# Two attention layers and a routed MLP on one Trainium2 core: places in a hand-written slot order moved, filler matmuls added, one weight load issued later

## The chip, the cores and the metric

The kernel is written in Bass for one core of one Trainium2 chip. Five engines run instruction streams of their own and meet only at semaphores: TensorE (PE, with the weight load PEld beside it), VectorE (DVE), ScalarE (ACT), GpSimd (POOL) and SyncE (SP, which issues DMAs). The metric is the device time of one execution in microseconds (us); lower is better.

## The reference

Four sequences of 512 tokens with 128 features go through a global and a local attention layer (16 query heads on 4 key heads of size 8; the local one sees 32 tokens back), a layer norm, a router that picks 2 of 8 experts for each token, the experts, and a last layer norm.

```python
def attn(x):                      # per sequence
    x = x + global_latent_attn(rmsnorm(x, norm1_w), ...)   # rope, q/k norm, causal softmax
    x = x + local_gqa_attn(rmsnorm(x, norm2_w), ...)       # the same, window of 32
    return x
def ffn(x):
    probs = softmax(x @ router_w.T); topk_p, topk_i = top_k(probs, 2)
    for e in range(8):
        mask = (topk_i == e).any(-1)
        mean_w = (normalised topk_p where chosen).sum() / max(mask.sum(), 1)
        h = silu(x @ gate_w[e].T) * (x @ up_w[e].T)
        out += mask * (h @ down_w[e].T) * mean_w
    return out
x = layernorm(x + attn(x)); x = layernorm(x + ffn(x))
```

## The kernel before

**Attention part.** The four sequences b = 0 to 3 ("first" to "fourth") are written as b = 2*it + u: buffers and semaphores exist twice (u = 0, 1). The work that sets the pace is a list of 56 "quads" of scores: ten for each sequence in the global layer (l = 0), two in the local one (l = 1). `TIMELINE` lays them out over 60 places; each place is two **slots**, so slots n run from 0 to 119. In each slot PE computes one half quad of scores into one of two banks of `ps_s` (`score`, lines 590 to 609), ACT takes its exponential (`exponential`, L913), and two places later PE multiplies by the values into one of two banks of `ps_o` (`value`, L630 for l = 0, L638 for l = 1). In the last slots there are places with no quad.

Everything else is hung on the slots by tables of numbers, one tuple per sequence. Each engine walks the slots in order and, behind the slot's own work, calls the pieces whose number is n, always in the order `second_layer` (b = 0 to 3), `first_layer`, `finish`, `route`. The engines don't reorder: a piece that waits holds up all that stands behind it on its engine.

- `FIRST[b]`: projections of the global layer, rotation and mean squares on DVE (L1083 to L1098), root and split into f16 terms (L1072 to L1114), turning of queries (L562) and keys (L572) on PE, copies of both (`copy_heads`, L1137, L1139, and ACT L895).
- `SECOND[b]`: the two outputs of the global layer are copied from `ps_o` (`copy_global`, L1144; index 0 and 1), turned (L656), normalised (`normalise`, L1153, L1155; index 1), turned back (L667), projected (L675) and added (`residual1`, L1166); then the local layer's projections, with rotation at index 5, root at 6, queries turned at 7, keys at 8.
- `FINISH[b]`: outputs of the local layer copied by ACT (L907), turned on PE and normalised on DVE (index 2), turned back on PE and copied by ACT (index 3), projected on PE and added on DVE with the layer norm's sums (`residual2`, L1174 to L1187; index 4); root on ACT (L921, L923) and the normalised result x1 on DVE (`first_result`, L1072 to L1074, L1196, L1198; index 5).
- `ROUTE[b]`: x1 turned (L683), router logits (L691), two winners chosen on DVE (`choose`, L1216 to L1227), ranks of the tokens counted on PE (`ranks`, L701), turned into places on DVE (`take_ranks`, `place`, L1232 to L1247). POOL then scatters the sequence's rows to DRAM with eight indirect DMAs (L500), each of 128 rows.

`ps_w` has two banks that all these pieces share. `Lease.wait_free` makes PE wait until the last reader of the bank is through. `ranks` uses bank 1, as `project_outputs` does.

**Expert part.** Once all ranks are known, DVE computes for 39 tiles of 128 rows the expert (`te_sb`) and the first row (`row_sb`), and then each expert's mean weight, which needs one small matmul (L803). SP loads the gate and up weights of each tile (512 KB, L421) and its rows (L424); rows may be loaded only when all scatters have landed. PE turns a tile (L833, L809), multiplies by gate and up (L818, 8 f32 products of two passes each) and by down (L827). POOL scatters the results (L511), and the last layer norm and the stores follow.

`keep_awake(times)` (L718) issues that many 128x128 f16 matmuls into `ps_s` that nobody reads, and waits for them; it is called once, ahead of the first scores, with `AWAKE` = 130.

## Time and profile before

| what | us |
|---|---|
| median of 3 runs | 409.25 (408.68, 409.25, 411.4) |
| the profiled execution | 406.79 |
| its span, first to last instruction | 405.0 |
| PE busy in it | 306.1 (76%) |
| DVE, ACT, POOL busy | 203.4, 179.6, 77.3 |

The span is what the views of the trace cover; the 1.8 us between it and the execution's own time lie around it. The attention part takes the span up to about 252 us, the experts run from 269 to 382, and the last norm and stores take the rest.

### The profile page before, as it was taken

To read this page: it belongs to the slowest core of one execution; us is meant where nothing else is said; L and a number is where in the kernel's file an instruction comes from. 1 tells how busy PE (TensorE), PEld (TensorE's weight loads), DVE (VectorE), ACT (ScalarE), POOL (GpSimd) and SP (SyncE) were. 2 spreads that over 40 slices of the span, in tenths; PEclk is the share of its full clock that TensorE was granted. 3 is DMA by queue.
4 is the path that set the end of the run, shared out by engine and by line. 5 is a ranking of instruction groups with operands and counts; after the bars stand their busy time and mean duration, and the time that the engine had idled before them with its cause. 6 is when DMAs were issued, how large, how long until landed. Compare 5 with 4: busy or idle time off the path is not lost.

```text
span 405.0 us, 9290 instructions
## 1 busy us (share of the span) xinstructions
PE 306.1 (76%) x3145; PEld 222.1 (55%) x3146; DVE 203.4 (50%) x647; ACT 179.6 (44%) x285; POOL 77.3 (19%) x100
## 2 busy tenths in 40 slices
PE   3789988886988689977845933059999999999700
PEld 3743435434454245534434522059999999999600
DVE  1844166544529642592476485824434434343345
ACT  2177876857666567772331502013232323323205
POOL 8000000000000007000043017602232323333300
PEclk9968999999899989995995865559999999999955
DMA  6999995000000001000000001356677767777163
GB/s 157 274 246 243 200 216 99 0 2 2 2 2 2 2 2 49 8 1 2 2 27 29 2 1 54 103 175 176 232 237 224 238 218 253 223 232 245 36 214 104
DMA packets 39599, 45.88 MB, mean 113 GB/s; under 512 B 3472, under 2 KB 32704, under 8 KB 39440
## 3 DMA queue, kind: packets, MB, share of 16 engines
q1 hardware_dynamic: 36640, 38.06, 36.3%
q0 software_dynamic: 2640, 7.29, 5.3%
q8 instruction: 20, 0.33, 0.3%
q10 hardware_dynamic: 288, 0.11, 0.1%
q14 instruction: 11, 0.09, 0.1%
HBM read 30.25 MB, written 15.20 MB: 112 GB/s over the span
## 4 chain that ended last, share of the span: by engine, by line
PE 35%; DVE 8%; DMA 3%; POOL 3%; ACT 3%; issue 2%; ACTq 0%; DVEq 0%; POOLq 0%; SPq 0%
PE ps_s L818 18%; PE ps_w L827 9%; POOL routed_rows L500 3%; PE ps_s L600 1%; PE ps_w L691 1%; DMA routed_rows<-x,slot 1%; PE ps_w L809 1%; PE ps_w L675 1%; DMA v<-expert_rows 1%; ACT x_in L1035 1%; PE ps_o L630 1%; DVE x L1198 1%; PE ps_s L609 1%; DVE stats L1426 1%; DMA expert_rows<-probs,idu 1%
## 5 line engine op out<-in xcount | busy, mean ns | idle before, releaser
L913 ACT ACTIVATE probs<-ps_s 128x1024 f32<-128x1024 f32 x96 | 95.4, 1022 | 45.2 <-PE ps_s L595 25.6
L818 PE MATMUL ps_s<-by_sin,staged 128*128 128x128 f32 x624 | 77.7, 279 | 0.0
L818 PEld LDWEIGHTS ps_s<-by_sin,staged 128*128 128x128 f32 x624 | 74.5, 196 | 0.0
L500 POOL DMA_INDIRECT routed_rows<-x,slot x32 | 31.2, 976 | 212.5 <-DVE slot L1247 133.5
L511 POOL DMA_INDIRECT expert_rows<-probs,idu x39 | 37.3, 957 | 85.1 <-DVE idu L1384 71.4
L1380 DVE TENSOR_TENSOR probs<-probs,ps_s 128x512 f32<-128x512 f32 x39 | 26.8, 687 | 53.2 <-PE ps_s L818 53.2
L1002 ACT ACTIVATE probs<-ps_s 128x512 f32<-128x512 f32 x39 | 23.3, 597 | 61.6 <-PE ps_s L818 61.6
L630 PE MATMUL ps_o<-probs,v 128*32 128x256 f32 (+3 forms) x512 | 45.5, 463 | 0.0
L827 PE MATMUL ps_w<-mlp_down_sb,probs 128*128 x312 | 42.4, 279 | 0.8 <-DVE probs L1390 0.7
L827 PEld LDWEIGHTS ps_w<-mlp_down_sb,probs 128*128 128x128 f32 x312 | 37.9, 192 | 2.3 <-issue 1.5
L590 PE MATMUL ps_s<-qT,kT 32*128 32x512 f16 (+3 forms) x256 | 32.8, 315 | 4.7 <-ACT probs L913 4.0
L595 PE MATMUL ps_s<-window_sb,half_sb 128*128 128x128 f16 x256 | 29.1, 228 | 0.0
L590 PEld LDWEIGHTS ps_s<-qT,kT 32*128 32x128 f16 x256 | 8.6, 93 | 31.1 <-issue 15.7
L1083 DVE TENSOR_TENSOR by_cos<-raw,rope_sb 128x640 f32<-128x640 f32 x8 | 6.6, 825 | 37.8 <-ACT raw L881 37.8
L595 PEld LDWEIGHTS ps_s<-window_sb,half_sb 128*128 128x128 f16 x256 | 14.8, 99 | 18.9 <-issue 18.9
L1008 ACT COPY by_sin<-ps_w 128x128 f32<-128x128 f32 x39 | 10.3, 265 | 33.1 <-PE ps_w L833 17.5
L1390 DVE SCALAR_TENSOR_TENSOR probs<-ps_w,mean_w,by_cos 128x128 f32<-128x128 f32 x39 | 13.7, 350 | 16.2 <-PE ps_w L827 16.2
L562 PE MATMUL ps_w<-half_sb,qk 128*128 128x128 f16 x128 | 10.0, 234 | 10.8 <-DVE qk L1114 5.1
L547 PE MATMUL ps_w<-wqkv,xT 128*128 128x192 f32 x64 | 15.0, 388 | 2.9 <-DMA xT<-in_x_feat 2.2
L895 ACT COPY qT<-ps_w 128x1024 f16<-128x1024 f16 x8 | 8.1, 1011 | 18.0 <-PE ps_w L562 18.0
L630 PEld LDWEIGHTS ps_o<-probs,v 128*32 128x32 f32 x512 | 12.2, 112 | 5.7 <-issue 0.4
L562 PEld LDWEIGHTS ps_w<-half_sb,qk 128*128 128x128 f16 x128 | 8.3, 104 | 12.1 <-issue 8.7
(188 smaller groups left out, 392.0 us busy)
## 6 DMA issues: line engine op xcount, KB each, us to landing
staged<-in_experts SPq DMA_DIRECT2D x39, 512.0 KB, 3.4
routed_rows<-pad_rows SPq DMA_DIRECT2D x8, 1139.0 KB, 19.0
by_cos<-routed_rows SPq DMA_DIRECT2D x39, 67.0 KB, 2.7
mlp_down_sb<-in_down_t POOLq DMA_DIRECT2D x1, 2048.0 KB, 14.8
v<-expert_rows SPq DMA_DIRECT2D x4, 512.0 KB, 5.8
x_in<-in_x_tok SPq DMA_DIRECT2D x4, 256.0 KB, 4.6
xT<-in_x_feat SPq DMA_DIRECT2D x4, 256.0 KB, 6.5
out<-x_in SPq DMA_DIRECT2D x4, 256.0 KB, 2.3
```

What stands on the lines that cost most here:

```text
L500: nc.gpsimd.indirect_dma_start(rows, bass.IndirectOffsetOnAxis(ap=slot[u][:, k, t:t + 1], axis=0), x1[it * HALVES + u][:, t, :], None).the ...
L511: nc.gpsimd.indirect_dma_start(parts, bass.IndirectOffsetOnAxis(ap=idu[n][:, 0:1], axis=0), ys[n], None).then_inc(placed[n], 16)
L547: last = nc.tensor.matmul(ps_w[:, n, 256 * t:256 * t + QKV], (xT[0][HALVES * it + u], xT[1][u])[l][:, P * tile:P * tile + P], wqkv[:, l, : ...
L562: last = nc.tensor.transpose(bank[:, 256 * c + P * t:256 * c + P * t + P], flat[:, 2 * n + t, P * c:P * c + P], eye16)
L590: nc.tensor.matmul(ps_s[:, n % 2, 512 * h + off:512 * h + off + width], kT[0][u][rows_j, PAD + P * kt:PAD + P * kt + P], qT[0][u][rows_j, ...
L595: last = nc.tensor.matmul(ps_s[:, n % 2, 512 * h + off:512 * h + off + P], eye16, window_sb[:, P:2 * P], start=False, stop=True, skip_grou ...
L630: last = nc.tensor.matmul(ps_o[32 * j:32 * j + HW, bank, P * kt:S], v1[u][:, kt, j, c % 2, :], probs[(2 * q + j // 2) % PN][:, col:col + w ...
L818: last = nc.tensor.matmul(ps_s[:, turn % 2, col:col + P], staged[turn][:, col:col + P], xsT[turn % 2], start=True, stop=True)
L827: last = nc.tensor.matmul(ps_w[:, 1, 0:D], hid[n][:, P * f:P * f + P], mlp_down_sb[:, bass.ds(e * (FC * D) + f * D, D)], start=(f == 0), s ...
L913: nc.scalar.activation(probs[n % PN][:, :], ps_s[:, n % 2, :], ACT.Exp, scale=SCALE).then_inc(exped.sem, 1)
L1002: nc.scalar.activation(sg[n], ps_s[:, n, 0:F], ACT.Silu).then_inc(silu_ready, 1)
L1380: nc.vector.tensor_tensor(hid[n], sg[n], ps_s[:, n, F:2 * F], ALU.mult).then_inc(hid_ready, 1)
```

## The change

Six edits, all in tables, in a bank number and in the order of a load. No arithmetic changes.

1. `AWAKE` goes from 130 to 165 filler matmuls; `BURSTS` adds 60 in slot 97 and 40 in slot 98, and `LAST_BURST` adds 60 behind the point at which the tile tables are ready, ahead of L803.
2. `copy_global` of the second half gets a table of its own, `COPIED`. For the first and the fourth sequence the number is the one it had; for the second it is 44 and not 48 (ahead of the rotation of the fourth sequence's first layer in the same slot), for the third 68 and not 72.
3. `FINISH` gets one more index: `residual2` has its own (5), behind `project_outputs` on PE (4), and the root and `first_result` have 6. For the first sequence they go to slots 61 (turned back), 63 (projected, residual) and 66 (result); for the second to 87, 87 and 89, behind the third's keys at 86 and 87. For the fourth the residual goes from 110 to 111.
4. `ROUTE`: the first sequence's logits go from 67 to 68, the second's from 88 to 90 (x1 turned) and 92 (logits); the third's `take_ranks` and `place` from 111 to 110.
5. `RANKS_BANK`: the ranks of the first and the third sequence use bank 0 of `ps_w`.
6. SP issues the weight load of tile 1 behind the row loads of tiles 0 and 1, and not ahead of the wait for the scatters.

```diff
-            for n in range(2):
-                load_experts(expert_of(n), n)
+            load_experts(expert_of(0), 0)
             firsts = [row_of(n) for n in range(2)]
             for u in range(HALVES):
                 sp.wait_ge(scattered[u].sem, scattered[u].per * PASSES)
             for n in range(2):
                 load_tile(firsts[n], n)
+            load_experts(expert_of(1), 1)
...
-                w[1].wait_free(pe)
+                bank = RANKS_BANK[HALVES * it + u]
+                w[bank].wait_free(pe)
...
-                    if n == steps[5]:
+                    if n == steps[6]:
                         guess_norm(it, u)
...
+                    if n == COPIED[b]:
+                        copy_global(it, u, 1)
                     if n == steps[1]:
-                        copy_global(it, u, 1)
                         normalise(chain, it, 0, u)
...
-                    if n == steps[4]:
+                    if n == steps[5]:
                         residual2(chain, it, u)
-                    if n == steps[5]:
+                    if n == steps[6]:
                         first_result(chain, it, u)
...
-AWAKE = 130
+AWAKE = 165
-FINISH = {0: (46, 48, 58, 60, 61, 64), 1: (70, 72, 78, 80, 81, 84), 2: (93, 95, 97, 98, 101, 103), 3: (105, 107, 108, 109, 110, 112)}
-ROUTE = {0: (67, 67, 67, 70, 70, 71), 1: (88, 88, 93, 95, 95, 97), 2: (106, 107, 109, 110, 111, 114), 3: (113, 113, 114, 115, 115, 117)}
-BURSTS = {}
-LAST_BURST = 0
+COPIED = {0: 24, 1: 44, 2: 68, 3: 92}
+FINISH = {0: (46, 48, 58, 61, 63, 63, 66), 1: (70, 72, 78, 80, 87, 87, 89), 2: (93, 95, 97, 98, 101, 101, 103), 3: (105, 107, 108, 109, 110, 111, 112)}
+ROUTE = {0: (68, 68, 68, 70, 70, 71), 1: (90, 92, 93, 95, 95, 97), 2: (106, 107, 109, 110, 110, 114), 3: (113, 113, 114, 115, 115, 117)}
+RANKS_BANK = (0, 1, 0, 1)
+BURSTS = {97: 60, 98: 40}
+LAST_BURST = 60
```

The diff adds four lines above some of the code, so lines of the changed kernel are higher by one to four than those named here.

DVE around slot 44, before: the copies of the third sequence's turned queries and keys, the rotation and mean squares of the fourth's first layer, then the copy of the second sequence's outputs out of `ps_o`.

```order
L1139 COPY kT_0<-ps_w 128x512
L1083 TENSOR_TENSOR by_cos<-raw,rope_sb 128x640
L1084 TENSOR_TENSOR by_sin<-raw,rope_sb 128x640
L1086 TENSOR_TENSOR rot<-by_cos,by_sin 128x80x4
L1087 TENSOR_TENSOR rot<-by_sin,by_cos 128x80x4
L1091 TENSOR_REDUCE ms<-xsq 128x4
L1092 TENSOR_REDUCE ms<-sq 128x4x20
L1094 TENSOR_SCALAR ms<-ms 128x4
L1097 TENSOR_SCALAR t_b<-ms 128x4
L1098 SCALAR_TENSOR_TENSOR ms<-ms,t_b 128x4x20
L1144 COPY o_sb_1<-ps_o 128x512
L1153 RECIPROCAL rden<-ps_w 128x32
```

The same place in the changed kernel:

```order
L1140 COPY kT_0<-ps_w 128x512
L1145 COPY o_sb_1<-ps_o 128x512
L1084 TENSOR_TENSOR by_cos<-raw,rope_sb 128x640
L1085 TENSOR_TENSOR by_sin<-raw,rope_sb 128x640
L1087 TENSOR_TENSOR rot<-by_cos,by_sin 128x80x4
```

The copy of `o_sb_1` moved ahead of nine instructions.

DVE in slots 83 to 88, before: the copy of the fourth sequence's first outputs, the second sequence's `first_result`, then the third's queries and keys (`qT_0`, `kT_0`). The second's `residual2` stands further up, between the third's mean squares and its root.

```order
L1132 COPY v_0<-v_0 32x12x8
L1144 COPY o_sb_0<-ps_o 128x512
L1072 SCALAR_TENSOR_TENSOR t_a<-ln_s 128x4
L1073 TENSOR_TENSOR t_b<-t_a,ln_s 128x4
L1074 SCALAR_TENSOR_TENSOR ln_s<-t_b,ln_s 128x4
L1196 COPY x_1<-ids_sb 128x4x4
L1198 TENSOR_SCALAR x_1<-z,ln_s 128x128 x4
L1137 COPY qT_0<-ps_w 128x4x256
L1139 COPY kT_0<-ps_w 128x512
```

The same place in the changed kernel:

```order
L1133 COPY v_0<-v_0 32x12x8
L1145 COPY o_sb_0<-ps_o 128x512
L1138 COPY qT_0<-ps_w 128x4x256
L1140 COPY kT_0<-ps_w 128x512
L1175 TENSOR_TENSOR z<-ps_w,x_both 128x512
L1178 BN_STATS stats<-z 128x6 x4
```

Queries and keys now come first; the whole of `residual2` and `first_result` stands behind them.

PE in slots 97 to 102, in the changed kernel: the turning of the third sequence's local outputs (L656), of its normalised outputs (L667), the fourth's queries and keys. Before, the rows are the same without the two of L719.

```order
L656 MATMUL ps_w<-eye_sb,o_sb_1 128x128 x4
L719 MATMUL ps_s<-half_sb 128x128 x60
L667 MATMUL ps_w<-eye_sb,on 128x2x64 x4
L719 MATMUL ps_s<-half_sb 128x128 x40
L562 MATMUL ps_w<-half_sb,qk_1 128x128 x16
L572 MATMUL ps_w<-half_sb,qk_1 128x128 x4
```

The fillers stand on either side of L667.

## Rows read from the trace of the kernel before

**Rows 1.** Windows: us, busy us (count) of PE, PEld, DVE, ACT, POOL, granted clock, DMA share, GB/s.

```profile
20.60:27.00 6.40, 5.59 (x27) 3.41 (x25) 1.22 (x3) 3.99 (x6) 0.00 (x0) 0.50 1.27 179
...
180.80:194.20 13.40, 10.79 (x78) 4.60 (x74) 3.33 (x12) 3.88 (x5) 0.00 (x0) 0.50 0.01 2
211.40:225.00 13.60, 7.96 (x53) 5.19 (x54) 10.26 (x35) 2.99 (x5) 4.16 (x5) 0.50 0.08 26
...
272.80:380.00 107.20, 107.12 (x947) 105.83 (x946) 43.98 (x113) 33.08 (x76) 35.32 (x37) 1.00 0.68 219
```

**Rows 2.** Timeline of the start: start us, us, engine, line, operation, [idle before <-releaser].

```profile
9.54 7.65 PE L718 MATMUL ps_s<-half_sb 128*128 128x128 f16 x130
...
19.58 1.30 PE L562 MATMUL ps_w<-half_sb,qk 128*128 128x128 f16 x16 [2.39 <-DVE qk L1114]
...
23.02 2.87 PE L547 MATMUL ps_w<-wqkv,xT 128*128 128x192 f32 x8
...
118.96 1.52 PE L547 MATMUL ps_w<-wqkv,xT 128*128 128x192 f32 x8
```

**Rows 3.** Timeline, slots 44 to 49.

```profile
95.61 0.82 DVE L1083 TENSOR_TENSOR by_cos<-raw,rope_sb 128x640 f32<-128x640 f32 x1 [8.82 <-ACT raw L881]
...
100.14 0.69 DVE L1144 COPY o_sb<-ps_o 128x512 f32<-128x512 f32 x1
...
100.98 1.08 PE L638 MATMUL ps_o<-probs,v 128*32 128x128 f32 x32 [3.01 <-DVE o_sb L1144]
...
102.61 1.91 PE L656 MATMUL ps_w<-eye_sb,o_sb 128*128 128x128 f32 x8
```

**Rows 4.** Timeline, slots 60 to 71.

```profile
134.04 0.62 PE L562 MATMUL ps_w<-half_sb,qk 128*128 128x128 f16 x8 [2.21 <-DVE z L1174]
...
137.68 0.59 PE L600 MATMUL ps_s<-half_sb,window_sb 128*128 128x512 f16 x2 [0.72 <-DVE kT L1139]
...
152.00 1.08 PE L638 MATMUL ps_o<-probs,v 128*32 128x128 f32 x32 [1.47 <-DVE o_sb L1144]
```

**Rows 5.** Timeline, slots 82 to 92.

```profile
172.67 0.69 DVE L1174 TENSOR_TENSOR z<-ps_w,x_both 128x512 f32<-128x512 f32 x1
...
173.16 0.27 ACT L890 ACTIVATE inv<-inv 128x84 f32<-128x84 f32 x1
...
175.20 0.24 DVE L1072 SCALAR_TENSOR_TENSOR t_a<-inv,ms 128x84 f32<-128x84 f32 x1
...
183.05 0.69 DVE L1137 COPY qT<-ps_w 128x1024 f16<-128x1024 f16 x1
...
185.12 1.01 PE L600 MATMUL ps_s<-half_sb,window_sb 128*128 128x512 f16 x2 [0.72 <-DVE kT L1139]
...
197.62 1.09 PE L656 MATMUL ps_w<-eye_sb,o_sb 128*128 128x128 f32 x8 [0.88 <-DVE o_sb L1144]
```

**Rows 6.** Timeline, from slot 97 to the tile tables: PE, DVE, POOL.

```profile
213.78 1.12 PE L667 MATMUL ps_w<-eye_sb,on 128*128 128x128 f32 x4 [5.75 <-DVE on L1161]
...
237.07 0.69 DVE L1174 TENSOR_TENSOR z<-ps_w,x_both 128x512 f32<-128x512 f32 x1 [0.44 <-PE ps_w L675]
...
241.63 0.96 POOL L500 DMA_INDIRECT routed_rows<-x,slot  x1 [24.85 <-issue]
...
251.29 0.17 DVE L1247 CAST slot<-r_s 128x8 uint32<-128x8 f32 x1
...
252.26 0.96 POOL L500 DMA_INDIRECT routed_rows<-x,slot  x1 [0.84 <-issue]
...
258.47 0.18 DVE L1365 CAST te_sb<-c_r 128x39 int32<-128x39 f32 x1
```

**Rows 7.** The chain that ended last, around the first tile: start us, us, what.

```profile
269.37 5.29 PE ps_s L818 x32
...
278.45 1.79 PE ps_s L818 x16
```

**Rows 8.** The indirect scatters of L500, from their issue.

```profile
DMA to landing us min/median/max: 2.3/2.3/4.6
```

6 lines of the change are left out of this document (3 added, 3 removed).

## The prediction

> **What bounds the kernel now.** I read the page's busy shares first, then the granted clock in windows, then the waits in the timeline. In the expert part PE is busy for 107.1 of 107.2 us at full clock [rows 1], and the change touches nothing inside that loop, so what can be won lies ahead of the first tile. There each piece hangs on the slot order of all engines: when PE has to stand, everything behind it slides by that time, and a wait removed pulls all the rest forward. So I look for the places where PE stands and at what each leaves behind. It leaves two things: the wait, and a lower clock. The granted clock is at one of two levels, 2.4 GHz (1.00 in the rows) or 1.2 GHz (0.50) [rows 1]; the long falls at 180.8 and 211.4 us last 13.4 and 13.6 us [rows 1]. At the low level the same eight matmuls of L547 take 2.87 us in place of 1.52 [rows 2].
>
> **The start: 35 more fillers.** 130 fillers take 7.65 us [rows 2], 58.8 ns each, so 165 end at 9.54 + 9.71 = 19.25 us. PE's next work waits for VectorE and starts at 19.58 [rows 2]: the fillers fit under that wait (cover left: 0.3 us; each 10 fillers beyond it would cost 0.6 us). What they fill is the 2.39 us in which PE stood, after which the clock was low from 20.6 to 27.0 us with PE busy for 5.6 of 6.4 us [rows 1, 2]. If that stretch runs at full clock, L547 gives 1.35 us and the turnings of queries and keys and the first scores about 0.8 us by the same ratio: 2.1 us. Bounds: 1.0 us (L547 alone, partly hidden by ScalarE's exponentials) and 3.0 us (about half of 5.6).
>
> **The second sequence's output copy at slot 44.** VectorE sat idle for 8.82 us ahead of the rotation [rows 3] and then did nine instructions before the copy at 100.14, for which PE waited 3.01 us with its values [rows 3]. Ahead of the rotation the copy costs nothing there: its source is complete two slots earlier than the projection that the rotation waits for. PE's wait goes, 3.0 us. Behind it the turning of outputs took 1.91 us where the same work takes 1.09 at full clock [rows 3, 5], so up to 0.8 us more, minus what VectorE (0.7 us less ahead of its normalisation) can't follow: 3.5 us, bounds 2.7 and 4.0. Late next are the exponentials of the same slots, which were through.
>
> **The first sequence's residual, and the third's copy (slots 58 to 72).** PE's wait for the normalised outputs moves behind one more slot of scores and values, and the 2.21 us wait of the queries' second half for `residual2` (they share a bank) goes [rows 4]. But the queries themselves wait for VectorE's split, which nothing moves, so PE stands there instead for about 2.4 us. Keys then follow at 134.0 instead of 136.6, the projection takes its 1.16 us behind them, and the score at 137.68 starts at about 135.6: 2.0 us. The residual, 2.5 us of VectorE, and the root two slots later now come after that, so x1 is ready about 0.9 us later than before and PE stands at its turning: about 1 us is left of the 2. At slot 71 PE no longer waits 1.47 us for `o_sb` [rows 4], since the copy went ahead of the router's chain. Sum about 2.0 us; bounds 0.9 (the second gain hidden) and 2.6.
>
> **The second sequence's residual (slots 81 to 92).** This is the largest term. Before, `residual2` stood from 172.67 to 175.20 ahead of the third's root, whose guess ScalarE had ready at 173.43: 1.8 us late. `first_result` then stood ahead of the third's queries (copy at 183.05) for another 1.9 us [rows 5]. Both go behind the keys. I carry 1.9 to the split and 3.9 to the keys; the projection of 1.16 us now sits behind the keys, so the score at 185.12 [rows 5] starts at about 181.6: 3.5 us. Its price comes at slot 90: the residual starts at 181.7 and takes 2.5 us, the root waits for slot 89's exponential, x1 is ready at about 186.9 and PE stands 1.6 us. The logits' wait for ScalarE's copy goes, as they stand two slots later. From the score to the turning of outputs at 197.62 [rows 5] I count 8.8 us instead of 12.5, if PE works at full clock; before, it was at 1.2 GHz for the first 9.1 us of that, busy for 10.8 of 13.4 us [rows 1]. Full clock: 7.0 us for the whole place; the low clock again: 3.5. The rows that are nearest are those at full clock, since VectorE's split comes 1.9 us sooner and so shortens PE's stand ahead of the fall; but new stands come, and I take 6.0.
>
> **Fillers in slots 97 and 98.** PE stood 5.75 us for the third's normalised outputs [rows 6]; the clock was low from 211.4 to 225.0 [rows 1]. 60 fillers take 3.5 us, 40 take 2.4, and both fit into those stands (5.75 us before L667, about 2.7 behind it), so they delay nothing; without that cover they would cost 5.9 us. They leave gaps of about 2.2 and 0.8 us. If the clock stays high, the turnings, one projection of 1.9 us and two scores give back about 2.1 us; if it falls in the gap, nothing. I take 1.0.
>
> **The third's places ahead of the fourth's residual.** This edit I expect to lose. GpSimd's scatter of the third's rows starts earlier (241.63 before, about 239.4 now), but the fourth's scatter started at 252.26, 0.8 us behind VectorE's slots (251.29 to 251.46), with GpSimd free 0.84 us before it [rows 6]: VectorE sets it. Its chain starts with the residual at 237.07 [rows 6]; now `take_ranks` and `place`, 1.2 us, stand first. Before, a part of them ran beside ScalarE's root: +0.8 us (bounds 0 and 1.3). The free bank 0 lets the ranks run at all before the residual; without it PE and VectorE would wait for each other.
>
> **One weight load behind the rows.** The slowest scatter took 4.6 us from issue to landing, where the median is 2.3 [rows 8]; it is the last one, issued while two loads of 512 KB were in flight. With one, I expect it to land 1.8 us sooner, bounds 1.0 and 2.2, and the first tile with it. Tile 1's weights are then issued about 1.5 us behind the rows and take 3.4 us; they are needed when the first tile's products are through, 1.8 to 3.5 us after these start, so they are just in time.
>
> **Fillers ahead of the first tile.** They start when the tables are ready, at about 258.7 [rows 6], and take 3.5 us, or at the low clock twice that, 7.1 us: up to 265.8, about 1 us behind the time at which the mean weights' matmul ran, whose result is needed only when the first tile is weighed. Cost 0, 0.5 at most if the rows land before the fillers end. The first 32 matmuls took 5.29 us [rows 7]; at the loop's pace of 1.79 for 16 they take 3.6 [rows 7], so 1.7 us are to be had if the clock is still high when the rows land. PE stands for 1 to 3 us between; I take 0 and keep 1.7 for the range.
>
> **The sum.** 2.1 + 3.5 + 2.0 + 6.0 + 1.0 - 0.8 + 1.8 = 15.6 us. The profiled execution took 406.79 (span 405.0), so its like would take 391.2. It lies 2.5 below the median of 409.25, so I forecast 393.7, rounded to **394**. All upper bounds (3.0 + 4.0 + 2.6 + 7.0 + 2.1 - 0 + 2.2 + 1.7 = 22.6) give 387; all lower (1.0 + 2.7 + 0.9 + 3.5 + 0 - 1.3 + 1.0 = 7.8) give 401.
>
> **The clock as a rival.** Before, the stands of 2.39 and 3.01 us were each followed by slow matmuls [rows 2, 3], and the changed kernel will still have stands of 1 to 2.4 us at five places. The Trainium skill ("TensorE: Matmul & The Clock Gate", the section on what is actually happening) says that the activity monitor runs free of the kernel, so that the point of a change of clock shifts from run to run. No single profile can show that. By that rule the falls come at other places in other runs, and the gain at each is a share, not all.
>
> **Rivals.** (1) The clock stays high wherever the fillers and moves close a gap: 387 to 390; for it speaks that all long stands but two are shortened, against it the five that are left. Chance 0.15. (2) The falls wander: the long fall of 13.4 us comes back behind the stand at slot 90 and the one at 211 stays: the terms of 6.0 and 1.0 become 3.5 and 0, the start 1.0: 398 to 401. Chance 0.2; the page's rule is this case. (3) The slots' pace is that of ScalarE's exponentials, which swallows the start's and slot 44's gain before slot 80: 5.6 us less, 399.3, with (2) up to 404. Against it, PE and not ScalarE was the one that stood. Chance 0.08. (4) The moves do not take effect: two of four copies keep their slot, and if the moved ones were never late, only fillers and load remain, 2.1 + 1.0 + 1.8: 404.5. The waits of 3.01 and 1.47 us on `o_sb` speak against it. Chance 0.06. (5) Slower: the moved residuals make x1 late, PE stands at its turning in slots 68 and 90, and each stand is followed by a fall of 13.4 us, in which work busy for 10.8 us costs about 5.4. Against 15.6 us of gains it decides from the third such new fall on (16.2 us): about 410, and with a fourth 415. Of the two old falls of that size one came ahead of L667 in a stand of 5.75 us [rows 1, 6]; the new ones are shorter. Chance 0.03.
>
> **How the numbers follow.** My forecast, 390 to 398, has 0.48. A change of less than 1% (4.1 us) is what a measurement of this kernel can't tell from none. Faster by over 1% is below 405.2: the forecast, (1), (2), (3) and 0.01 of (4), which lies at the border, 0.92; within 1% is the rest of (4), 0.05; slower is (5), 0.03. The range 388 to 402 holds the forecast, half of (1), (2) and most of (3), 0.81 in all; it leaves out the lower half of (1), the end of (3), and (4) and (5).
>
> **What would show it.** In the changed profile: clock 1.0 from 20 to 27 us; no wait of values for `o_sb` near 97 and 149; the score behind the third's keys at least 8 us earlier than 185.1 with the gains before it (about 174); fillers of 3.5 and 2.4 us at about 195 to 202; the third's scatter 8 or more us ahead of where the fourth's residual chain puts the fourth's; the last scatter landing in under 3.5 us; the loop's tiles unchanged at 2.7 us. Wrong would make me: a stand of over 3 us at slots 68 or 90, the expert loop starting with a wait for tile 1's weights, or a low clock over more than 25 us between 20 and 230.

## The result: 1.2% faster in the first measurement, 2.3 and 2.8% in two more; the forecast of 394 missed

Four runs of the changed kernel took 403.62 to 405.87 us, median 404.87, against 409.07 for the kernel before: a ratio of 0.9884, 95% interval 0.9835 to 0.9933. The forecast was 394, with a range of 388 to 402. The profiled execution took 404.21 us (span 402.4), 2.6 less than that of before, where 15.6 had been forecast.

Timed again on two other chips (e5_control and e12_control2 below) the same kernel had ratios of 0.9716 (0.9671 to 0.9761) and 0.9769 (0.9723 to 0.9816), medians 400.19 and 403.53 against 410.06 and 412.60. All ratios here leave out runs over 1.5% above the fastest of their kernel; the medians hold all. So, by the medians, some 9.5 us are gained on those chips and 4.2 on the first, and the profiled execution of before (406.79), which carried the sum, was faster than every one of the 48 timed runs of that kernel (407.3 to 418.2).

Below are the changed kernel's windows, the same as in [rows 1] and two more (27.00 and 194.80):

```profile
20.60:27.00 6.40, 3.84 (x32) 2.35 (x32) 2.59 (x5) 5.29 (x8) 0.00 (x0) 1.00 1.20 176
27.00:44.00 17.00, 16.82 (x110) 5.23 (x109) 6.48 (x18) 10.07 (x12) 0.00 (x0) 0.50 1.16 264
180.80:194.20 13.40, 9.52 (x148) 5.86 (x149) 6.88 (x27) 4.87 (x7) 0.00 (x0) 1.00 0.01 2
194.80:201.60 6.80, 6.13 (x62) 4.62 (x55) 3.44 (x14) 1.07 (x2) 0.00 (x0) 0.53 0.00 0
211.40:225.00 13.60, 12.24 (x192) 9.08 (x193) 9.71 (x36) 6.40 (x10) 2.05 (x2) 0.87 0.05 16
272.80:380.00 107.20, 105.71 (x923) 103.47 (x921) 43.11 (x111) 32.80 (x74) 36.13 (x38) 1.00 0.66 212
```

The low clock left 20.6 to 27.0 us, as forecast. It came back at 27 for 17 us, in which PE was busy for 16.82 of 17.00 us. The kernel before had a short low stretch here too, from 30.5 to 33.9 us, which the prediction did not see; its window:

```profile
27.00:44.00 17.00, 15.91 (x169) 6.56 (x168) 8.82 (x22) 14.33 (x18) 0.00 (x0) 0.90 1.14 265
```

At the start (compare [rows 2]) the timeline of PE, in the changed kernel, has a stand right ahead of the fall; the single line behind it is the same place in the kernel before:

```profile
9.49 9.66 PE L719 MATMUL ps_s<-half_sb 128*128 128x128 f16 x165
19.54 1.05 PE L562 MATMUL ps_w<-half_sb,qk 128*128 128x128 f16 x16 [0.38 <-DVE qk L1115]
...
22.49 1.52 PE L547 MATMUL ps_w<-wqkv,xT 128*128 128x192 f32 x8
...
26.71 0.39 PE L590 MATMUL ps_s<-qT,kT 32*128 32x128 f16 x4 [1.51 <-ACT probs L914]
...
29.55 1.94 PE L630 MATMUL ps_o<-probs,v 128*32 128x512 f32 x8
```

```profile
28.15 0.39 PE L590 MATMUL ps_s<-qT,kT 32*128 32x128 f16 x4 [0.57 <-ACT probs L913]
```

The fillers fit, and L547 takes 1.52 us as forecast. But then PE stands 1.51 us for ScalarE's exponential, where it stood 0.57 before, so of L547's 1.35 us 0.94 are lost again. The values (L630) take 1.94 us at the low clock, 1.06 at full.

Slots 44 to 49, DVE and PE (compare [rows 3]): the copy of `o_sb` now comes 2.9 us ahead of the rotation, and PE's values don't wait.

```profile
96.60 0.69 DVE L1145 COPY o_sb<-ps_o 128x512 f32<-128x512 f32 x1 [5.91 <-PE ps_o L630]
98.89 1.08 PE L638 MATMUL ps_o<-probs,v 128*32 128x128 f32 x32
99.53 0.83 DVE L1084 TENSOR_TENSOR by_cos<-raw,rope_sb 128x640 f32<-128x640 f32 x1 [2.24 <-ACT raw L882]
...
103.24 1.04 PE L656 MATMUL ps_w<-eye_sb,o_sb 128*128 128x128 f32 x8
```

Slots 60 to 67, PE (compare [rows 4]): the queries wait 2.49 us for the split (forecast: about 2.4), and x1 comes late, PE stands 0.93.

```profile
131.95 1.05 PE L562 MATMUL ps_w<-half_sb,qk 128*128 128x128 f16 x16 [2.49 <-DVE qk L1115]
137.28 0.59 PE L600 MATMUL ps_s<-half_sb,window_sb 128*128 128x512 f16 x2
...
144.34 0.66 PE L683 MATMUL ps_w<-eye_sb,x 128*128 128x128 f32 x4 [0.93 <-DVE x L1199]
```

Slots 87 to 96, PE (compare [rows 5]):

```profile
181.78 0.60 PE L600 MATMUL ps_s<-half_sb,window_sb 128*128 128x512 f16 x2
...
186.99 0.66 PE L683 MATMUL ps_w<-eye_sb,x 128*128 128x128 f32 x4 [1.49 <-DVE x L1199]
...
190.33 1.09 PE L656 MATMUL ps_w<-eye_sb,o_sb 128*128 128x128 f32 x8 [0.91 <-DVE o_sb L1145]
192.91 1.03 PE L691 MATMUL ps_w<-router_sb,x1T 128*128 128x8 f32 x8 [1.48 <-DVE on L1156]
193.87 1.48 PE L638 MATMUL ps_o<-probs,v 128*32 128x128 f32 x32
...
197.06 2.07 PE L675 MATMUL ps_w<-wo_sb,oT 128*128 128x128 f32 x8 [0.67 <-ACT oT L918]
199.07 1.94 PE L638 MATMUL ps_o<-probs,v 128*32 128x128 f32 x32
```

The fourth's outputs (L656) stand 7.3 us earlier than before, at 190.33 against 197.62. The next line is new: the second's logits (L691), now in slot 92 and not 88, stand behind L656, which has just taken both banks of `ps_w`, and wait 1.48 us until VectorE has normalised out of their bank. The clock falls 0.5 us behind them (low from 194.4 to 201.2 us), and of the 7.3 us 2.7 are left at the third's outputs.

From slot 97 on, PE and the last engines before the first tile (compare [rows 6, 7]):

```profile
205.14 3.51 PE L719 MATMUL ps_s<-half_sb 128*128 128x128 f16 x60
211.10 0.76 PE L667 MATMUL ps_w<-eye_sb,on 128*128 128x128 f32 x4 [2.45 <-DVE on L1162]
211.66 3.94 PE L719 MATMUL ps_s<-half_sb 128*128 128x128 f16 x40
214.56 0.19 DVE L1115 COPY qk<-qk 128x128 f16<-128x128 f16 x1
215.65 1.07 PE L562 MATMUL ps_w<-half_sb,qk 128*128 128x128 f16 x16
...
247.35 0.17 DVE L1248 CAST slot<-r_s 128x8 uint32<-128x8 f32 x1
254.54 0.18 DVE L1367 CAST te_sb<-c_r 128x39 int32<-128x39 f32 x1
254.78 5.64 PE L719 MATMUL ps_s<-half_sb 128*128 128x128 f16 x60 [8.60 <-DVE te_sb L1367]
...
263.56 0.45 PE L834 MATMUL ps_w<-eye_sb,by_cos 128*128 128x128 f32 x1 [2.35 <-DMA by_cos<-routed_rows]
264.70 6.04 PE L819 MATMUL ps_s<-by_sin,staged 128*128 128x128 f32 x32
```

The 60 fillers in slot 97 fit. The 40 in slot 98 took 3.94 us and not the 2.4 forecast, as the clock was low from 211.5 to 214.9; VectorE's split was through at 214.75, and the queries (L562) started 0.9 us behind it, so here the fillers held PE up. The last 60 took 5.64 us, within their stand. The row for the first tile is turned 4.5 us earlier than before, but the first 32 products take 6.04 us and not 5.29.

### The profile page after: what moved, and what is told of

Read it like the earlier page. It is cut to its first block, busy times and chain, and to the rows that moved or that the text cites. A ratio compares the mean times of both kernels' runs of the same rounds, so it can differ in the third digit from the quotient of the medians.

```text
span 402.4 us, 9685 instructions
## 1 busy us (share of the span) xinstructions
PE 321.0 (80%) x3340; PEld 235.1 (58%) x3341; DVE 203.7 (51%) x647; ACT 179.9 (45%) x285; POOL 77.7 (19%) x100
## 4 chain that ended last, share of the span: by engine, by line
PE 41%; DVE 10%; issue 4%; ACT 3%; DMA 3%; POOL 3%; DVEq 0%; ACTq 0%; POOLq 0%; SPq 0%
PE ps_s L819 18%; PE ps_w L828 9%; POOL routed_rows L500 3%; PE ps_o L638 2%; PE ps_w L675 1%; PE ps_o L630 1%; PE ps_w L810 1%; DMA routed_rows<-x,slot 1%; DVE x L1199 1%; PE ps_s L590 1%; DMA v<-expert_rows 1%; PE ps_s L719 1%; ACT x_in L1036 1%; PE ps_s L595 1%; PE ps_w L656 1%
## 5 line engine op out<-in xcount | busy, mean ns | idle before, releaser
L819 PE MATMUL ps_s<-by_sin,staged 128*128 128x128 f32 x624 | 78.6, 281 | 0.0
L500 POOL DMA_INDIRECT routed_rows<-x,slot x32 | 31.7, 990 | 209.5 <-DVE slot L1248 135.8
L630 PE MATMUL ps_o<-probs,v 128*32 128x256 f32 (+3 forms) x512 | 48.0, 485 | 0.0
L590 PE MATMUL ps_s<-qT,kT 32*128 32x512 f16 (+3 forms) x256 | 34.3, 328 | 6.2 <-ACT probs L914 5.3
L595 PE MATMUL ps_s<-window_sb,half_sb 128*128 128x128 f16 x256 | 30.7, 238 | 0.0
L719 PE MATMUL ps_s<-half_sb 128*128 128x128 f16 x325 | 22.8, 242 | 8.6 <-DVE te_sb L1367 8.6
L719 PEld LDWEIGHTS ps_s<-half_sb 128*128 128x128 f16 x325 | 22.4, 111 | 9.0 <-DVE te_sb L1367 8.7
L595 PEld LDWEIGHTS ps_s<-window_sb,half_sb 128*128 128x128 f16 x256 | 15.6, 102 | 20.2 <-issue 20.2
L1392 DVE SCALAR_TENSOR_TENSOR probs<-ps_w,mean_w,by_cos 128x128 f32<-128x128 f32 x39 | 13.7, 351 | 16.9 <-PE ps_w L828 16.8
L630 PEld LDWEIGHTS ps_o<-probs,v 128*32 128x32 f32 x512 | 12.7, 115 | 6.1 <-issue 1.2
L547 PE MATMUL ps_w<-wqkv,xT 128*128 128x192 f32 x64 | 13.7, 362 | 2.7 <-DMA xT<-in_x_feat 2.1
```

Of the source, the lines that this page charges most:

```text
L500: nc.gpsimd.indirect_dma_start(rows, bass.IndirectOffsetOnAxis(ap=slot[u][:, k, t:t + 1], axis=0), x1[it * HALVES + u][:, t, :], None).the ...
L547: last = nc.tensor.matmul(ps_w[:, n, 256 * t:256 * t + QKV], (xT[0][HALVES * it + u], xT[1][u])[l][:, P * tile:P * tile + P], wqkv[:, l, : ...
L590: nc.tensor.matmul(ps_s[:, n % 2, 512 * h + off:512 * h + off + width], kT[0][u][rows_j, PAD + P * kt:PAD + P * kt + P], qT[0][u][rows_j, ...
L595: last = nc.tensor.matmul(ps_s[:, n % 2, 512 * h + off:512 * h + off + P], eye16, window_sb[:, P:2 * P], start=False, stop=True, skip_grou ...
L630: last = nc.tensor.matmul(ps_o[32 * j:32 * j + HW, bank, P * kt:S], v1[u][:, kt, j, c % 2, :], probs[(2 * q + j // 2) % PN][:, col:col + w ...
L719: last = nc.tensor.matmul(ps_s[:, 0, 0:P], eye16, eye16, start=True, stop=True)
```

## The experiments

Since one profile says little of the clock, the main reading is a table of stretches, taken from the timelines of all 18 profiles. Each stretch runs between two marks that every kernel has: outputs turned (L656) in slots 24, 58, 72, 92, 97 and 107, outputs turned back in slot 50, the fourth's slot numbers (DVE, L1247 of before), the first row turned (L833), the first and the last product with down (L827). First column: time of the first mark; each other column is the length of the stretch that ends at the mark it names ("places" the slot numbers, "row" the first row, "down" the first product with down, "loop" the last).

```
us                24  24-50  50-58  58-72  72-92  92-97 97-107 -places   -row  -down   loop
before         58.12  48.85  15.53  30.96  44.16   9.21  24.45   20.01  16.74   6.57 106.69
e2_before_165  58.33  49.91  15.54  30.95  44.21   9.21  24.47   19.98  16.79   6.61 109.52
changed        62.00  44.30  17.00  30.68  36.35  13.77  22.49   20.76  16.21   7.12 108.08
e5 the same    58.22  44.30  18.59  30.64  36.35  15.24  22.44   21.45  16.34   7.04 107.19
e12 the same   61.86  44.30  18.59  28.79  36.35  13.69  22.46   21.30  16.78   6.90 109.47
e1_awake130    55.13  44.29  15.54  29.37  36.34  15.26  22.47   21.50  15.25   7.51 108.84
e3_moves       63.91  44.31  17.02  29.26  36.34  15.31  24.32   21.09  16.43   6.10 109.08
e10_early      55.29  44.30  17.12  27.80  36.34  13.77  22.49   21.36  15.83   7.15 108.89
e16 the same   55.05  44.30  18.60  30.36  36.34  14.96  21.83   21.08  15.65   6.26 109.79
e13_fill92     55.14  44.31  17.05  29.28  36.34  11.02  21.83   20.98  15.04   6.26 110.37
e14_early91    55.46  44.31  17.11  27.82  37.53  10.10  22.47   20.75  15.91   7.08 108.75
e4_logits91    62.67  44.29  17.01  29.23  37.53  11.30  22.49   20.57  16.60   6.92 108.22
e7_both_loads  58.95  44.31  15.54  30.62  37.53   9.20  22.49   20.57  17.71   6.44 106.97
e8_third_back  62.22  44.31  18.58  30.65  37.53   9.21  23.35   19.60  16.09   6.25 106.27
e6_tail        59.42  44.29  15.54  30.62  37.52   9.22  22.49   19.34  17.93   4.64 107.60
e9_tail2       57.96  44.31  15.54  31.38  38.37   9.91  22.38   22.15  15.77   5.03 109.83
e11_both       55.64  44.30  18.48  30.40  37.53  11.32  22.50   18.54  15.30   6.69 108.28
e15_best_loads 55.49  44.33  18.46  30.39  37.53  11.32  22.49   18.65  16.81   6.06 108.74
```

Some stretches (24-50, 72-92) repeat within 0.1 us for the same code in all profiles but two (24-50 in e2, 1.1 us longer than before; 72-92 in e9, 0.8 us longer than in e8); others take two or three values for the same code, apart by 1.5 to 3 us. Below, "of before" is the median over the median of the kernel before on that chip, six runs against eleven. Each group of four was timed together, the first and the last group on the same chip:

| run | median, us | of before | ratio, 95% interval |
|---|---|---|---|
| e1_awake130 | 402.69 | 0.975 | 0.9628 (0.9562 to 0.9694) |
| e2_before_165 | 415.54 | 1.006 | 0.9971 (0.9906 to 1.0037) |
| e3_moves | 408.24 | 0.989 | 0.9901 (0.9843 to 0.9959) |
| e4_logits91 | 400.42 | 0.970 | 0.9683 (0.9630 to 0.9737) |
| e5_control | 400.19 | 0.976 | 0.9716 (0.9671 to 0.9761) |
| e6_tail_fillers | 395.29 | 0.964 | 0.9622 (0.9574 to 0.9670) |
| e7_both_loads | 397.50 | 0.969 | 0.9680 (0.9640 to 0.9720) |
| e8_third_back | 398.19 | 0.971 | 0.9690 (0.9644 to 0.9736) |
| e9_tail2 | 398.23 | 0.965 | 0.9527 (0.9461 to 0.9592) |
| e10_early | 397.62 | 0.964 | 0.9654 (0.9608 to 0.9700) |
| e11_both | 392.69 | 0.952 | 0.9480 (0.9429 to 0.9531) |
| e12_control2 | 403.53 | 0.978 | 0.9769 (0.9723 to 0.9816) |
| e13_fill92 | 394.39 | 0.960 | 0.9604 (0.9535 to 0.9674) |
| e14_early91 | 394.42 | 0.960 | 0.9617 (0.9565 to 0.9669) |
| e15_best_loads | 393.56 | 0.958 | 0.9592 (0.9532 to 0.9652) |
| e16_early_again | 398.90 | 0.971 | 0.9725 (0.9669 to 0.9781) |

**e1_awake130**, the changed kernel with `AWAKE` back at 130.

```diff
-AWAKE = 165
+AWAKE = 130
```

> The changed kernel with 130 fillers at the start and not 165. Theory A (the start decides): in the changed kernel the low clock no longer lies at 20.6 to 27.0 us, where PE works little, but at 27 to 44 us, where it is busy all the time, and PE's keys at slot 15 came 3.9 us later than before. With 130 fillers the start should look as before again: keys near 43.3 us in place of 47.2, low clock for 6.8 and 3.4 us and not for 17.1. Total 400.5 to 402, unless a fall comes elsewhere instead. Theory W (falls wander from run to run, whatever the fillers): the total stays at 404.9 within 1 us, and the profile may show either start. Prediction as recorded (the 35 fillers gain 2.1 us): 407.

Median 402.69 us, 0.975 of before, runs from 395.87 to 406.0. By the medians that is the level of the same kernel with 165 (0.976, 0.978); by the ratio, 0.9628 against 0.9716 and 0.9769, it is lower. So no gain of the 35 fillers is seen, and whether they cost up to 1.4% is not shown. The profile shows a start that was not known yet, at full clock up to 125 us, which brings slot 24 to 55.13. Theory A expected two low stretches there and the keys of slot 15 near 43.3 us; there was none, and the keys came at 40.32: it fails. Nor is the forecast of 407 (0.995 of 409.07) met.

**e2_before_165**, the kernel before with 165.

> The kernel before with 165 fillers and not 130, nothing else. Theory A: 3.9 us slower at slot 15, low clock for some 17 us from 27 us on, total about 413; part of it may be hidden behind the 3.0 us wait at slot 44. Theory W: 409, with the fall in either place. Prediction as recorded: 407, low clock gone from 20 to 27 us.

Median 415.54, 1.006 of before; ratio 0.9971, interval 0.9906 to 1.0037: no change. Theory A's 413 is outside that interval; the forecast 407 is inside, but the median is on the other side and the profile has nothing of the gain: slot 24 came at 58.33, against 58.12 without the fillers. The clock was high from 20 to 27 us and low from 28.4 to 35.3, behind a stand of 1.52 us for the exponential. In all nine profiles with 165 fillers and none in slots 2 to 4, the low stretch at 20 us is gone and one stands at 27 to 30 us; of the three with 130, two have both and e1 has neither.

**e3_moves**, the changed kernel without any added filler and with both loads as before.

```diff
-            load_experts(expert_of(0), 0)
+            for n in range(2):
+                load_experts(expert_of(n), n)
...
-            load_experts(expert_of(1), 1)
...
-AWAKE = 165
+AWAKE = 130
-BURSTS = {97: 60, 98: 40}
-LAST_BURST = 60
+BURSTS = {}
+LAST_BURST = 0
```

> The changed kernel with 130 fillers at the start, no fillers in slots 97 and 98 or behind the tables, and both first weight loads ahead of the rows as before: only the moved places and the other bank are left. By the two traces the moves gained 4.5 us at slot 44, 1.2 at the third's keys, lost 1.5 at the first sequence's x1, gained 3.7 at the keys of slots 86 and 87 and 4 more until slot 92. Theory A: 401 to 404, since fillers at 97 and 98 gave about 2 us and the load nothing. If the moves gain less than the traces say because the clock falls elsewhere, 405 to 407.

Median 408.24, 0.989 of before, ratio 0.9901 (0.9843 to 0.9959). The profile has the long fall, 17 us from 29.5 us on, with 130 fillers as well (slot 24 at 63.91), so its length isn't the 165 fillers' doing. Stretch 97-107 takes 24.3 us without fillers and 22.4 to 22.5 with them.

**e4_logits91**, the second's logits one slot earlier, ahead of L656.

```diff
-... 1: (90, 92, 93, 95, 95, 97) ...
+... 1: (90, 91, 93, 95, 95, 97) ...
```

> The changed kernel with the second sequence's logits in slot 91 and not 92. In the changed kernel they stand behind the turning of the fourth's outputs, which holds their bank until VectorE has normalised: PE waits 1.48 us there, and the clock falls 1.5 us later for 6.8 us. Theory B (that wait is the lost ground: the lead of 7.3 us at slot 92 shrinks to 2.7 at the third's outputs): the wait goes, x1's copy by ScalarE is ready at slot 91, total 402 to 403.5. Rival (the fall comes anyway, since PE stands 0.9 and 1.5 us beside it): 404 to 404.5, the low clock of 6.8 us near 194 stays.

Median 400.42, 0.970 of before. The changed kernel wasn't on this chip, so the total says little alone; e14 makes the comparison. In the stretches: 72-92 takes 1.2 us more (the logits are in it now), 92-97 takes 11.3 in place of 13.7 to 15.3.

**e5_control and e12_control2**, the changed kernel itself, on two more chips.

> The changed kernel unchanged, on another chip and with another profile. Theory W, now the leading one (the places and lengths of the low stretches are drawn anew in each execution): the profile shows other low stretches than the first one of this same kernel; the run times spread over 6 us or more, and they fall as the mean clock rises, some 0.35 us for each microsecond less at the low level. Theory A (the 165 fillers bring the 17 us fall at 27 us): it stands there again, keys of slot 15 at 47.2 us within 0.5.

> The changed kernel unchanged on the same chip as the three others of this call, for the comparison: 0.976 of the kernel before, as in the call before this one, spread 6 to 8 us. If the first measurement (0.988) was the typical one, 0.985 to 0.99.

A window of e5_control, then of e12_control2:

```profile
27.00:44.00 17.00, 15.22 (x162) 6.31 (x162) 8.86 (x22) 14.37 (x18) 0.00 (x0) 0.90 1.17 259
```

```profile
27.00:44.00 17.00, 16.81 (x112) 5.35 (x110) 6.26 (x17) 9.81 (x13) 0.00 (x0) 0.51 1.14 246
```

One kernel, two executions: between 27 and 44 us the mean clock is 0.90 in the one and 0.51 in the other. PE's work is the same, and slot 24 comes 3.6 us apart, at 58.22 against 61.86 us. It isn't the chip either: e5, e6, e7 and e8 have the same code up to slot 69 and ran on one chip, and their low stretches at 28 to 30 us, behind the stand for the exponential, lasted 3.4, 6.8, 6.8 and 17.1 us. Theory A's fall of 17 us, tied to the 165 fillers, is refuted, and theory W holds in part: in these profiles the code decides where a fall can come, and something that differs between executions how long it lasts. What that is stays open. The Trainium skill ("TensorE: Matmul & The Clock Gate", the section on what is actually happening) says that the activity monitor runs free of the kernel. The trace agrees, in that the same code met the change of clock at 30.4 us in e5 and at 27.2 in e12.

What a low microsecond goes with can be estimated from e1's fastest and slowest run: 395.87 us at a mean clock of 0.907 and 406.0 at 0.873. By the mean, 73 and 103 us were low (twice the missing share of the spans, 394.0 and 404.2): 10.1 us of time for 29.4 us, 0.34 each (a line through all six runs of e1 gives 0.35; through those of the other runs 0.15 to 0.44).

**e6_tail_fillers**, e4 with fillers in PE's stands behind the attention part.

```diff
-BURSTS = {97: 60, 98: 40}
-LAST_BURST = 60
+BURSTS = {97: 60, 98: 40, 112: 85, 113: 40, 117: 100}
+LAST_BURST = 130
```

> The changed kernel with the logits in slot 91, and PE kept at work in the stands behind the attention part: fillers of 85 in slot 112, 40 in slot 113, 100 in slot 117, and 130 and not 60 behind the tables. In the kernels so far the clock is low for 24 to 37 us there. If the stands cause the low clock: x1's turning 0.66 us and not 1.12, the fourth's logits 1.03 and not 1.88, the first 32 products about 3.6 us and not 6.0: 3 to 4 us faster than the same kernel with 60 fillers. Rival: the rows wait for scatters anyway and the clock falls in the last short stand: 0 to 1 us. Rival on the other side: the fillers run at the low clock, twice as long, and hold up the first tile by 2 us or more.

Median 395.29, 0.964 of before. Its timeline, PE ahead of the first tile:

```profile
245.91 10.16 PE L719 MATMUL ps_s<-half_sb 128*128 128x128 f16 x130 [3.04 <-issue]
256.37 0.31 PE L834 MATMUL ps_w<-eye_sb,by_cos 128*128 128x128 f32 x1
257.26 3.80 PE L819 MATMUL ps_s<-by_sin,staged 128*128 128x128 f32 x32
```

Theory and the rival on the other side are both seen: at full clock the first 32 products take 3.80 us and not 6.04, and the 130 fillers, behind a stand of 3.04 us and at the low clock for a good part, took 10.16 us and held up the row (stretch "-row" 17.9 in place of 16). The median lies 2.2 and 2.9 us below those of e7 and e8 on the same chip, less than the 3 to 4 expected; the intervals of the ratios overlap, so this gain is likely and not shown.

**e7_both_loads**, e4 with both weight loads ahead of the rows.

> The changed kernel with the logits in slot 91, and both first weight loads ahead of the rows as in the kernel before. Prediction as recorded (one load in flight lets the last scatter land 1.8 us sooner): 1.8 us slower. By the traces so far (from the last scatter's issue to the rows' load 4.8, 4.8 and 4.5 us with two loads, 4.3, 4.5 and 3.2 with one): 0.3 us slower, which the times can't show; the profile: 4.5 to 4.8 us from the last scatter to the rows' load.

Median 397.50, 0.969 of before, like e4 (0.970) and e8 (0.971). The last scatter was issued at 249.20 and the rows at 255.06, 5.9 us later: longer than expected. Over all profiles without tail fillers the stretch "-row" is 16.92 us on average with two loads (four profiles) and 15.97 with one (ten), so one load brings 0.95 us; "-down" then takes 6.43 us with two and 6.85 with one, which gives 0.4 back. Three of the four also lack the fillers ahead of the first tile, so the 0.95 is not the load's alone; the two pairs with the same fillers (e7 and e4, e15 and e11) have 1.1 and 1.5.

**e8_third_back**, e4 with the third's places and the fourth's residual in their old slots.

```diff
-... 3: (105, 107, 108, 109, 110, 111, 112)}
+... 3: (105, 107, 108, 109, 110, 110, 112)}
-... 2: (106, 107, 109, 110, 110, 114) ...
+... 2: (106, 107, 109, 110, 111, 114) ...
-RANKS_BANK = (0, 1, 0, 1)
+RANKS_BANK = (1, 1, 1, 1)
```

> The changed kernel with the logits in slot 91, and the third's places and the fourth's residual in the slots they had before, ranks all in bank 1. Prediction as recorded: this order is 0.8 us better, as the third's places (1.2 us of VectorE) no longer stand ahead of the fourth's residual: from the turning back of the fourth's outputs to its last slot numbers 17.5 us and not 18.1 to 18.3. Rival (the places are hidden beside ScalarE's work): no difference within 0.2 us.

VectorE in e8_third_back, then in the changed kernel: residual (L1175) and slot numbers (L1248) of the third and the fourth.

```profile
231.25 0.69 DVE L1175 TENSOR_TENSOR z<-ps_w,x_both 128x512 f32<-128x512 f32 x1
...
234.84 0.17 DVE L1248 CAST slot<-r_s 128x8 uint32<-128x8 f32 x1
```

```profile
233.48 0.17 DVE L1248 CAST slot<-r_s 128x8 uint32<-128x8 f32 x1
233.68 0.69 DVE L1175 TENSOR_TENSOR z<-ps_w,x_both 128x512 f32<-128x512 f32 x1
```

From slot 107 to the fourth's places: 19.60 us here, 20.57 in e4 and in e7, 0.97 us for the edit, close to the 0.8 forecast. The median (398.19) can't show it.

**e9_tail2**, e8 with the fillers fitted.

```diff
-BURSTS = {97: 60, 98: 40}
-LAST_BURST = 60
+BURSTS = {97: 60, 98: 40, 112: 85, 113: 50, 117: 145}
+LAST_BURST = 105
```

> Logits in slot 91, the third's places and the fourth's residual where they were before, and the fillers behind the attention part fitted better: 85 in slot 112, 50 in 113, 145 in 117 (PE stood 3.0 us there with 100, and the 130 behind the tables then took 10.2 us at the low clock and held up the first tile by 2.9 us), 105 behind the tables. Expected against the kernel with 130: 1.0 us from the third's places, 2.9 from the fillers that end in time: about 391 in place of 395. If the clock falls there anyway, 394 to 396.

Median 398.23, 0.965 of before: a miss, by the median no better than e6. The ratio, 0.9527, is lower than e6's 0.9622, but it rests on two runs (391.96 and 394.58), so whether e9 is better stays unclear. The profile, of a run at 398.18 us, has the clock low from 222.6 to 232.8 us: it fell behind the stand of 1.22 us ahead of L667, 4.5 us before the first of these fillers, which then took 7.63 us (85) and not 4.9, and the fourth's chain took 2.5 us more than in e8. So these fillers don't forbid a fall ahead of them. They do shorten it: between 218 and 275 us the clock is low for 27 to 38 us in the fourteen profiles without such fillers, and for 3.4 to 10.2 us in the four with them.

**e10_early and e16_early_again**: the changed kernel, with fillers in slots 2, 3 and 4 into the bank of `ps_o` that nobody uses yet, where PE stands for exponentials.

```diff
+            def keep_busy(times):
+                for _ in range(times):
+                    nc.tensor.matmul(ps_o[:, 1, 0:P], eye16, eye16, start=True, stop=True)
...
+                if n in EARLY:
+                    keep_busy(EARLY[n])
...
+EARLY = {2: 22, 3: 3, 4: 5}
```

> The changed kernel, and 22, 3 and 5 fillers in slots 2, 3 and 4 that write into the bank of outputs nobody uses yet, so that PE no longer stands 1.5, 0.2 and 0.3 us for the exponentials there. In all but one profile so far the clock fell at 27 to 31 us, for 3.4, 6.8 or 17.1 us, right behind these stands. Theory C (the stands bring the fall, chance only its length): no low stretch between 20 and 60 us, keys of slot 15 at 40 to 41 us, no run above 402, median 3 to 5 us below the control. Theory W in its pure form (it falls wherever): low stretch there as before, median like the control's within 1.5 us.

> The kernel of e10_early again, on the chip of the three others of this call. If the early fillers keep the clock: no low stretch from 20 to 100 us once more, 0.963 of the kernel before, spread under 5 us. If that was luck: a low stretch at 27 to 31 us, 0.976.

Medians 397.62 and 398.90, 0.964 and 0.971 of before; the control beside the first had 403.53. Timeline of PE and windows of e10_early, then windows of e16_early_again:

```profile
25.11 1.39 PE L726 MATMUL ps_o<-half_sb 128*128 128x128 f16 x22
26.79 0.39 PE L590 MATMUL ps_s<-qT,kT 32*128 32x128 f16 x4 [0.29 <-ACT probs L920]
```

```profile
27.00:44.00 17.00, 16.93 (x208) 7.73 (x208) 8.27 (x21) 15.34 (x18) 0.00 (x0) 1.00 1.14 252
44.00:109.00 65.00, 56.93 (x688) 29.25 (x679) 36.66 (x84) 50.05 (x67) 0.00 (x0) 1.00 0.53 77
```

```profile
27.00:44.00 17.00, 16.94 (x208) 7.63 (x206) 8.03 (x21) 15.34 (x19) 0.00 (x0) 1.00 1.10 239
44.00:109.00 65.00, 56.77 (x686) 29.33 (x679) 36.66 (x84) 50.02 (x66) 0.00 (x0) 1.00 0.51 78
```

Full clock from 20 to 109 us both times, and in all six profiles that have these fillers slot 24 comes at 55.05 to 55.64 us; in the twelve without them it came at 55.13 once and at 57.96 to 63.91 else. The run times lie within 4.6 and 3.6 us; those of e1, e5 and e12 lie within 10.1, 8.1 and 4.8. Theory C holds for this place: with the stand of 1.5 us filled no fall came in six profiles, with the stand (0.6 us in the kernel before, 1.1 to 1.5 in the others) one came in eleven of twelve. The lower part of the expected ratio (0.963) came once, 0.971 the second time.

**e13_fill92 and e14_early91**: e10 with 22 fillers ahead of the logits in slot 92, and e10 with the logits in slot 91.

```diff
+                if (it, u) == (0, 1):
+                    keep_awake(22)
                 w[1].wait_free(pe)
```

> The changed kernel with the early fillers of e10_early, and 22 fillers in slot 92 ahead of the second's logits, where PE stands 1.5 us for the bank. The logits stay behind the wait. Theory F (the fall behind the stand is the loss): no low stretch near 186 to 195 us, from the turning in slot 92 to the next one 10.5 to 11.5 us and not 13.8, total 2.5 to 4 us under e10_early. Theory B (the wait itself holds back the chain): 13.7 us as before, total the same within 1 us.

> The changed kernel with the early fillers, and the second's logits in slot 91. In four profiles with the logits in slot 91 the stretch took 9.2 us (three) or 11.3 us (one), in six with them in slot 92 13.7 to 15.3. Expected by both theories: 9.2 to 11.3 us there and 3 to 5 us under e10_early in total. If the total gains less than 2 us, the stretch isn't on the path that I take it for.

Medians 394.39 and 394.42, beside 398.90 for e16 on the same chip: 4.5 us each. PE in slot 92, in e16_early_again, then in e13_fill92:

```profile
187.22 1.41 PE L691 MATMUL ps_w<-router_sb,x1T 128*128 128x8 f32 x8 [1.48 <-DVE on L1162]
188.56 1.94 PE L638 MATMUL ps_o<-probs,v 128*32 128x128 f32 x32
192.22 2.08 PE L675 MATMUL ps_w<-wo_sb,oT 128*128 128x128 f32 x8 [0.67 <-ACT oT L924]
```

```profile
183.05 1.39 PE L721 MATMUL ps_s<-half_sb 128*128 128x128 f16 x22
184.69 1.03 PE L693 MATMUL ps_w<-router_sb,x1T 128*128 128x8 f32 x8 [0.26 <-DVE on L1164]
185.65 1.08 PE L638 MATMUL ps_o<-probs,v 128*32 128x128 f32 x32
188.00 1.16 PE L675 MATMUL ps_w<-wo_sb,oT 128*128 128x128 f32 x8 [0.67 <-ACT oT L926]
```

With the wait filled, and as long as before, the work behind it runs at full clock and the stretch takes 11.0 us. The kernel before needs 9.2, but there the logits stand in the stretch ahead: moved to slot 91 they lengthen that by 1.2 us. So of the 4.5 to 6.1 us that 92-97 takes more than before, 1.2 are the logits' own work, which only changed its stretch, 0.6 the wait, and 2.7 to 4.3 the low clock. Theory F holds for the larger part, as far as one profile shows and 4.5 us in the medians, B for 0.6 us. The wait of 1.48 us isn't the only way in for the fall: with the logits in slot 91 it is gone, and still five of the eight profiles have a low stretch of 3.4 or 6.8 us at this place (low from 192.1 us on in e4, 188.5 in e9), behind stands of 1.49 and 1.11 us for x1 and `o_sb`. With the logits in slot 92 it was 6.8 or 10.2 us in seven of seven.

**e11_both and e15_best_loads**: logits in slot 91, third's places back, early and late fillers; the second with both loads ahead of the rows.

> Both together: the fitted fillers at the end, logits in slot 91, the third's places back, and the early fillers. If both hold, 387 to 389 with a spread of 3 us; if only the end's do, like the kernel without the early ones, about 391, with a spread of 6 us or more.

> The fastest kernel so far (logits in slot 91, third's places back, early and late fillers) with both first weight loads ahead of the rows. With one load the last scatter to the rows' load took 2.8 to 4.5 us, with two 4.5 to 5.9, so 1 us is lost; but in the fast kernel the second tile's products wait for their weights, which were issued behind the rows (first 32 products 5.4 us in place of 3.6 to 3.8), so up to 1.6 us is won. Expected: the same total within 1 us, first 32 products 3.6 to 3.9 us if the clock is high. Prediction as recorded: 1.8 us slower.

e11: median 392.69, ratio 0.948 (0.9429 to 0.9531), beside 403.53 for the changed kernel on that chip: the fastest version, 2.7% under the changed one, though 3.7 us over the 389 that was expected at most (one run had 388.77), and its runs spread over 9.3 us and not 3. e15: median 393.56, 0.958 of before on its chip, e11 0.952: the expected tie, and no sign of 1.8 us. The first 32 products took 5.01 us against 5.43, not the 3.6 to 3.9 expected at full clock, as a low stretch of 3.4 us stood there in both.

## Why the prediction was wrong, step by step

The two profiles, before and changed, stretch by stretch against the sum:

| step | forecast | measured | what the runs showed |
|---|---|---|---|
| start, 35 fillers (mark 24) | -2.1 | +3.9 | no gain in e1 or e2; the fall came behind the next stand |
| copy at slot 44 (24-50) | -3.5 | -4.55 | the same in all 16 profiles that have it |
| nothing forecast (50-58) | 0 | +1.5 | 0, 1.5 or 3 for the same code |
| first's residual, third's copy (58-72) | -2.0 | -0.3 | -3.2 at full clock (e10), x1 late as named |
| second's residual (72-92) | -6.0 | -7.8 | of it -1.2 are the logits, which left the stretch; -6.6 with them in it (e4, e6 to e8) |
| nothing forecast (92-97) | 0 | +4.6 | 1.2 the logits' own work, 0.6 their new wait for a bank, 2.7 the fall behind it |
| fillers 97, 98 (97-107) | -1.0 | -2.0 | -0.1 without them (e3), though those in slot 98 held PE up by 0.9 |
| third's places (-places) | +0.8 | +0.75 | 1.0 (e8) |
| one load (-row, -down) | -1.8 | 0.0 | -0.95 and +0.4 over 14 profiles |
| loop | 0 | +1.4 | 106.3 to 110.4 over 18 profiles |

The sum of the third column is -2.5. **The step that failed first** was "If that stretch runs at full clock, L547 gives 1.35 us and the turnings of queries and keys and the first scores about 0.8". The stretch did run at full clock, but PE then waited 0.94 us more for ScalarE (1.51 us and not 0.57), and that stand, which the prediction leaves out, was the one that lets the clock fall. The prediction followed each stand to the low clock behind it, but only for the stands that the diff touches, and it left out the low stretch that the kernel before already had from 30.5 to 33.9 us.

**The step that cost most in the code** was one sentence on the second sequence: "The logits' wait for ScalarE's copy goes, as they stand two slots later." They do, but behind `turn_outputs`, which leases both banks: the sentence weighs what the logits read and not what they write. With the fall behind it this cost 3.4 us in the profile (0.6 the wait, 2.7 the low clock), and 3.3 to 4.9 in all seven profiles with this order and no fillers there. The bank's lease was told in front of the prediction, and bank against bank was weighed for `ranks`, not here.

**The load** was mis-sized: 1.8 forecast, bounds 1.0 and 2.2; 0.95 measured on average, and 0.4 of it given back in the next stretch. The landing of the last scatter varies by more than that: from its issue to the rows' load 4.3 us in the changed profile against 4.8 before, 3.2 in e1.

**The basis** was 406.79 us and its loop of 106.69, both at the fast end of what this kernel does. The 2.5 us I added back for the median were right in kind.

Right in kind were slot 44 (4.55 us, over its upper bound of 4.0), the second's residual (6.6 for 6.0), the fillers in slots 97 and 98 (2.0 for 1.0) and the loss by the third's places (0.75 for 0.8). Of the rivals, (2) came nearest in its mechanism: its falls wander, and they come behind stands. It had 398 to 401; what it lacked is the fall at 27 us, which it took for gone. Rival (4) came nearest by the number, 404.5 beside 404.87, and by luck: it says that the moves take no effect, and the waits for `o_sb` are gone and 72-92 is 7.8 us shorter. Rival (3), ScalarE's pace, did swallow the start's own 1 us, but not slot 44's.

Of the signs that the prediction named, the clock of 1.0 from 20 to 27 us and the missing waits for `o_sb` came true. The score behind the third's keys came 3.3 us earlier (181.78) and not 8, and the rows' load 4.3 us behind the last scatter's issue, where a landing under 3.5 was named. One of its signs of being wrong came as well: the clock was low for 41 us between 20 and 230 us, where it named 25. The kernel before had 44: the low time was moved and hardly reduced.

Open: why one execution has a low stretch of 3.4 us and another of the same code one of 17.1; why the clock falls between 109 and 118 us in 12 of the 18 profiles (0, 1.5 or 3 us), where PE's longest wait is 1.09 us (ahead of L572); and what makes the loop wander by 4 us. In the windows of [rows 1] and above PE is busy for 107.12 and 105.71 of 107.20 us at full clock, and the DMA queues moved 219 and 212 GB/s; whether weights or rows came late was not taken apart.
